# Cross-attention: the product of probabilities and values, one batch per 64-row tile

**Profiler page.** How to read it: one execution, slowest core, us unless ns; L and a number is a source line. 1 busy time by engine, 2 the same in 40 slices (tenths; PEclk the granted TensorE clock), 3 DMA queues, 4 the chain that set the end, 5 groups by cost and what they waited for, 6 DMA issues and landing times. The chain is left out here.

```text
span 4165.4 us, 79657 instructions
## 1 busy us (share of the span) xinstructions
PE 3618.3 (87%) x30240; PEld 3130.8 (75%) x30240; DVE 2521.9 (61%) x4217; ACT 1534.5 (37%) x2753; POOL 1250.8 (30%) x1155
## 2 busy tenths in 40 slices
PE   5888884888887599999999999999999996888886
PEld 4777762555554599998999989999899995676765
DVE  5666643777776355556555565555655554777676
ACT  2433331333333233334333343334333332444443
POOL 1222213656565222222222222222222221333333
PEclk9999997999999799999999999999999998999998
DMA  3111111000000211012101210111110012111110
GB/s 93 38 38 30 33 28 45 15 23 15 23 18 13 71 36 35 30 52 65 36 30 39 62 52 30 38 32 61 51 40 30 30 31 62 31 40 26 35 35 17
DMA packets 203559, 157.02 MB, mean 38 GB/s; under 512 B 85104, under 2 KB 198480, under 8 KB 203216
## 3 DMA queue, kind: packets, MB, share of 16 engines
q1 hardware_dynamic: 194128, 146.52, 12.0%
q10 hardware_dynamic: 9344, 9.31, 0.7%
HBM read 126.43 MB, written 29.36 MB: 37 GB/s over the span
## 5 line engine op out<-in xcount | busy, mean ns | idle before, releaser
L1644 ACT ACTIVATE x_kT<-psum,cols 128x256 f32<-128x256 f32 x512 | 214.7, 471 | 716.0 <-PE psum L1814 716.0
L1601 POOL TENSOR_TENSOR x_pn<-x_sc,x_rs 128x512 f32<-128x512 f32 x128 | 133.7, 1044 | 1000.5 <-DVE x_rs L1761 1000.5
L1905 PE MATMUL psum<-x_pT,x_v 128*128 128x128 f32 x2048 | 244.8, 278 | 71.1 <-DVE x_pT L1780 63.8
L1780 DVE COPY x_pT<-psum 64x256 f32<-64x256 f32 x256 | 108.0, 422 | 322.7 <-PE psum L1891 316.8
L1905 PEld LDWEIGHTS psum<-x_pT,x_v 128*128 128x128 f32 x2048 | 233.5, 192 | 84.9 <-issue 84.9
L1652 ACT ACTIVATE x_qT<-psum,x_bq_scaled 128x256 f32<-128x256 f32 x512 | 214.6, 471 | 165.4 <-PE psum L1814 165.4
L1746 DVE TENSOR_REDUCE x_mx<-psum 128x8 f32<-128x520 f32 x128 | 88.6, 692 | 294.1 <-PE psum L1870 294.1
L159 PE MATMUL psum<-l_wproj,l_act 128*128 128x256 f32 x1024 | 236.7, 391 | 29.7 <-ACT l_act L393 14.9
L159 PEld LDWEIGHTS psum<-l_wproj,l_act 128*128 128x128 f32 x1024 | 196.8, 195 | 72.3 <-ACT l_act L2116 24.0
L843 POOL TENSOR_TENSOR l_m<-l_rT,l_st 128x512 f32<-128x512 f32 x128 | 192.2, 1517 | 138.1 <-issue 87.3
L1814 PE MATMUL psum<-x_ctx_k_lo,x_wk_hi 128*128 128x256 f32 x1024 | 206.3, 283 | 27.8 <-POOL x_ctx_k_lo L1575 27.7
(11 more groups left out here) (268 smaller groups left out, 9227.8 us busy)
## 6 DMA issues: line engine op xcount, KB each, us to landing
l_ctxT<-in_ctxT SPq DMA_DIRECT2D x128, 128.0 KB, 2.7
x_ctxT<-in_ctxT SPq DMA_DIRECT2D x64, 256.0 KB, 2.7
scratch<-l_outt SPq DMA_DIRECT2D x32, 256.0 KB, 2.2
l_x_in<-scratch SPq DMA_DIRECT2D x32, 256.0 KB, 2.8
l_x_res<-scratch SPq DMA_DIRECT2D x32, 256.0 KB, 3.1
x_x_in<-scratch SPq DMA_DIRECT2D x32, 256.0 KB, 3.2
cross_part<-x_outt SPq DMA_DIRECT2D x32, 256.0 KB, 3.9
x_x_res<-cross_part SPq DMA_DIRECT2D x32, 256.0 KB, 3.8
```

Source lines behind the costliest of these rows:

```text
L1601: nc.gpsimd.tensor_tensor(pn[t][:], sc[t][:, :, 0:S], rs[:, t, :].unsqueeze(2).to_broadcast([P, H, S]), ALU.mult).then_inc(p_ready, 1)
L1644: nc.scalar.activation(kT[:, h, :, 0:S], bank(PS, 4 + h // 2, [2, NB, S])[:, h % 2, :, :], ACT.Identity, bias=heads("bk", hs)[:, h:h + 1]) ...
L1905: mm = nc.tensor.matmul(bank(PS, (5, 6, 7, 0)[n], [4, P])[:, h % 4, :], v[:, t, h * HD:(h + 1) * HD], pT[t][:, h, :], start=True, stop=True)
```

**Timings so far.**

- time, median of 3 runs: 4172.41 us (4171.14 to 4188.99)
- the profiled execution: 4167.18 us, span 4165.4 us
- PE busy: 3618.3 us, 87% of the span
- PE weight load busy: 3130.8 us, 75%
- VectorE busy: 2521.9 us, 61%
- ScalarE busy: 1534.5 us, 37%
- GpSimd busy: 1250.8 us, 30%
- the window 2000 to 3400 us: PE busy, granted clock: 1343.25 of 1400 us, 1.00

**Computes.**

```python
def _cross_attention(q_in, kv_in, wq, bq, wk, bk, wv, bv, wo, bo, bias_k, bias_v):
    b, q_len, _ = q_in.shape
    t = kv_in.shape[1]
    qh = (q_in @ wq + bq).reshape(b, q_len, H, K)
    kh = (kv_in @ wk + bk).reshape(b, t, H, K)
    vh = (kv_in @ wv + bv).reshape(b, t, H, K)
    kh = jnp.concatenate([kh, jnp.broadcast_to(bias_k, (b, 1, H, K))], axis=1)
    vh = jnp.concatenate([vh, jnp.broadcast_to(bias_v, (b, 1, H, K))], axis=1)
    scale = jnp.sqrt(jnp.asarray(K, q_in.dtype))
    logits = jnp.einsum('bqhk,bthk->bhqt', qh, kh) / scale
    weights = jax.nn.softmax(logits, axis=-1)
    ctx = jnp.einsum('bhqt,bthk->bqhk', weights, vh).reshape(b, q_len, H * K)
    return ctx @ wo + bo
...
res = x
h = _layer_norm(x, ln1_scale, ln1_offset)
x = res + _cross_attention(h, xf_1, wq1, bq1, wk1, bk1, wv1, bv1, wo1, bo1, bias_k1, bias_v1)
res = x
h = _layer_norm(x, ln2_scale, ln2_offset)
x = res + _cross_attention(h, xf_2, wq2, bq2, wk2, bk2, wv2, bv2, wo2, bo2, bias_k2, bias_v2)
```

**Patch.**

`pT[t]` keeps only the 64 queries of each batch beside its 64 key rows: no zeros, and no memset for them. The product runs per batch: 64 rows of `v` and `pT`, 64 streamed columns, 32 matmuls a trip in place of 16, alternating between the lower and the upper 64 partitions. A bank now holds one batch with all 8 heads, in place of two batches with 4 heads. There are two signals of finished banks in a trip (`o_ps`), one after each tile `t`, in place of four.

```diff
-        pT = [sb(f"pT{t}", [P, H, P]) for t in range(NP)]
+        pT = [sb(f"pT{t}", [P, H, S]) for t in range(NP)]
...
-        o_ps, o_hi, o_lo = (sem(n, NP * NG) for n in ("o_ps", "o_hi", "o_lo"))
+        o_ps, o_hi, o_lo = sem("o_ps", NP), sem("o_hi", NB), sem("o_lo", NB)
...
-            return pT[t][own, hh:H:2, own], bank(PS, 2 * t, [NU, P])[keys, :, own]
+            return pT[t][own, hh:H:2, :], bank(PS, 2 * t, [NU, P])[keys, :, own]
+
+        def attended(n):
+            tok = slice(S * n, S * n + S)
+            return oT[0][:, :, tok], oT[1][:, :, tok], bank(PS, (5, 6, 7, 0)[n], [H, S])
...
-            nc.gpsimd.memset(pT[0][:], 0.0).then_inc(setup, 1)
-            nc.gpsimd.memset(pT[1][:], 0.0).then_inc(setup, 1)
...
             def attended_hi(i, hs):
-                for n in range(NP * NG):
-                    act_e.wait_ge(o_ps, NP * NG * i + n + 1)
-                    t, h = n // NG, n % NG * 4
-                    nc.scalar.copy(oT[0][:, h:h + 4, t * P:(t + 1) * P],
-                                   bank(PS, (5, 6, 7, 0)[n], [4, P])).then_inc(o_hi, 1)
+                for n in range(NB):
+                    act_e.wait_ge(o_ps, NP * i + n // 2 + 1)
+                    hi, _, ps = attended(n)
+                    nc.scalar.copy(hi, ps).then_inc(o_hi, 1)
...
             def attended_lo(i, hs):
-                for n in range(NP * NG):
-                    dve.wait_ge(o_hi, NP * NG * i + n + 1)
-                    t, h = n // NG, n % NG * 4
-                    part = (slice(None), slice(h, h + 4), slice(t * P, (t + 1) * P))
-                    nc.vector.tensor_tensor(oT[1][part], bank(PS, (5, 6, 7, 0)[n], [4, P]),
-                                            oT[0][part].bitcast(F32), ALU.subtract
+                for n in range(NB):
+                    dve.wait_ge(o_hi, NB * i + n + 1)
+                    hi, lo, ps = attended(n)
+                    nc.vector.tensor_tensor(lo, ps, hi.bitcast(F32), ALU.subtract
                                             ).then_inc(o_lo, 1)
...
             def attend(i, hs):
                 pe.wait_ge(v_ready, NP * NG * i + NP * NG)
-                for n in range(NP * NG):
-                    t = n // NG
+                for t in range(NP):
                     pe.wait_ge(pT_ready[t], 4 * i + 4)
-                    if not (isinstance(i, int) and i == LAST) and n < 3:
-                        pe.wait_ge(k_ready, H * (i + 1) + 2 * n + 4)
-                    for h in range(n % NG * 4, n % NG * 4 + 4):
-                        mm = nc.tensor.matmul(bank(PS, (5, 6, 7, 0)[n], [4, P])[:, h % 4, :],
-                                              v[:, t, h * HD:(h + 1) * HD], pT[t][:, h, :],
-                                              start=True, stop=True)
+                    if not (isinstance(i, int) and i == LAST):
+                        pe.wait_ge(k_ready, H * (i + 1) + (6, 8)[t])
+                    for h in range(H):
+                        for b2 in range(2):
+                            own = slice(S * b2, S * b2 + S)
+                            mm = nc.tensor.matmul(attended(2 * t + b2)[2][:, h, :],
+                                                  v[own, t, h * HD:(h + 1) * HD],
+                                                  pT[t][own, h, :], start=True, stop=True)
                     mm.then_inc(o_ps, 1)
```

More of the change, by code:

```diff
@@ L1495, in raw_as, with by_batch @@
             return raw[n % 2][:].rearrange("p (c n) -> p c n", c=(H if n == O else DC))
-        def block_diagonal(t, b2, hh):
+        def by_batch(t, b2, hh):
             own, keys = slice(64 * b2, 64 * b2 + 64), slice(64 * hh, 64 * hh + 64)
-            return pT[t][own, hh:H:2, own], bank(PS, 2 * t, [NU, P])[keys, :, own]
+            return pT[t][own, hh:H:2, :], bank(PS, 2 * t, [NU, P])[keys, :, own]
+        def attended(n):
+            tok = slice(S * n, S * n + S)
+            return oT[0][:, :, tok], oT[1][:, :, tok], bank(PS, (5, 6, 7, 0)[n], [H, S])
         def before_half(ahead):
@@ L1611, in _ @@
             act_e.wait_ge(pr.consts_in, 48)
-            act_e.wait_ge(setup, 4)
+            act_e.wait_ge(setup, 2)
             def weight_hi(n, hs):
@@ L1665, in turned @@
                     for hh in range(2):
-                        dst, src = block_diagonal(1, b2, hh)
+                        dst, src = by_batch(1, b2, hh)
                         nc.scalar.copy(dst, src).then_inc(pT_ready[1], 1)
             def attended_hi(i, hs):
-                for n in range(NP * NG):
-                    act_e.wait_ge(o_ps, NP * NG * i + n + 1)
-                    t, h = n // NG, n % NG * 4
-                    nc.scalar.copy(oT[0][:, h:h + 4, t * P:(t + 1) * P],
-                                   bank(PS, (5, 6, 7, 0)[n], [4, P])).then_inc(o_hi, 1)
+                for n in range(NB):
+                    act_e.wait_ge(o_ps, NP * i + n // 2 + 1)
+                    hi, _, ps = attended(n)
+                    nc.scalar.copy(hi, ps).then_inc(o_hi, 1)
             staggered_halves(act_e, [(1, exps(0)), (1, exps(1)), before_half(2)(extra_keys),
@@ L1688, in _ @@
                                         ).then_inc(setup, 1)
-            dve.wait_ge(setup, 4)
+            dve.wait_ge(setup, 2)
             def weight_lo(n, hs):
@@ L1778, in turned @@
                     for hh in range(2):
-                        dst, src = block_diagonal(0, b2, hh)
+                        dst, src = by_batch(0, b2, hh)
                         nc.vector.tensor_copy(dst, src).then_inc(pT_ready[0], 1)
             def attended_lo(i, hs):
-                for n in range(NP * NG):
-                    dve.wait_ge(o_hi, NP * NG * i + n + 1)
-                    t, h = n // NG, n % NG * 4
-                    part = (slice(None), slice(h, h + 4), slice(t * P, (t + 1) * P))
-                    nc.vector.tensor_tensor(oT[1][part], bank(PS, (5, 6, 7, 0)[n], [4, P]),
-                                            oT[0][part].bitcast(F32), ALU.subtract
+                for n in range(NB):
+                    dve.wait_ge(o_hi, NB * i + n + 1)
+                    hi, lo, ps = attended(n)
+                    nc.vector.tensor_tensor(lo, ps, hi.bitcast(F32), ALU.subtract
                                             ).then_inc(o_lo, 1)
@@ L1807, in _ @@
             pe.wait_ge(pr.consts_in, 48)
-            pe.wait_ge(setup, 4)
+            pe.wait_ge(setup, 2)
             def product3(out, w_parts, x_parts, pick_w, pick_x, chunks):
```

**Effect.** New time over old: 1.0226, so slower.

The changed kernel takes 4267.46 us, the median of 4 runs (4257.77 to 4287.51), against 4171.77 us (4170.24 to 4188.99) of the kernel before: ratio 1.0226, 95% interval 1.0181 to 1.0271. It is slower beyond the noise; whether by more than 2% the interval leaves open. The profiled execution took 4257.77 us, with a span of 4256.0 us; it is the fastest of the four, and its granted clock over the whole span is 0.932, where the slowest, 4287.51 us, has 0.924.

What follows compares the result with a forecast made beforehand. The PE was taken to bound the cross-attention stage. The product was to stay at 3.65 us a trip, with 6 us added for changing back to full tiles: 4176 us, 8 times in 10 between 4130 and 4212.

Steps and rivals of the forecast that it cites:

- The product gains nothing on the PE, since weight loads pace it: Attention product: every instruction still loads 128 weight columns, so 64 instructions take 3.65 us a trip, as 32 did before.
- The loads of two row groups overlap: Attention product: a pair of instructions in two row groups costs about one load, 115 ns, so 57 ns each.
- The way to slower that was named: Attention product: the two groups' loads don't overlap, 7.4 us a trip, 240 us more, 4410 us; no separate chance given.
- The pause ahead is unchanged: PE ahead of the attention product: its 1.22 us pause ends on copies of turned probabilities, which the change doesn't shorten.
- Changing back to full tiles costs 0.1 us: After the attention product: the queries' first load is delayed by an estimated 0.1 us a trip, 6 us over 64.
- The later, paired results cost nothing: Result copies: they come later in pairs, but lo parts (0.69 us each) still finish before the scores need them.
- So only what the product itself costs on the PE can move the time: Cross-attention stage: the PE works nearly without a break in a 30.1 us trip, so only the product's PE time counts.

**Why the prediction was wrong.**

The main cause of the 96 us: the PE's granted clock falls from 1.00 to 0.50 in the attention product of 25 of the 64 trips, for 6.8 us each, and work takes nearly twice as long there (query matmuls start 0.21 us apart in place of 0.12). Such a trip is 3.2 us longer, 80 us in all. It falls because the new product gives each row of the array half the columns in the same time, right behind a pause of 1.22 us. With 128 streamed columns put back into the new product, its tiles and signals kept, the kernel took 4187.6 us in place of 4267.5, at a clock of 1.00. With the pause filled by unneeded matmuls it took 4179.4 us. The old kernel with only the product's streamed columns halved (half of the product is left out) took 4254.4 us.

- **The product gains nothing on the PE, since weight loads pace it: right.** At full clock it took 3.79 us a trip, 3.83 us before. Streaming 128 columns in place of 64 left it at 3.79 us; loading 64 weight columns in place of 128 brought it to 2.08 us. The Trainium skill, page "TensorE: Matmul & The Clock Gate", section "LDWEIGHTS (loading the stationary operand)", says that a load's time goes by its columns and not by its rows. The traces agree: a load of 128 columns has a median of 192 ns with 128 rows and 188 ns with 64.
- **The loads of two row groups overlap: right.** 64 instructions in 3.65 us are 57 ns each, and a full tile's took 114 ns. The row that the prediction took this from, two row groups with 256 streamed columns, shows 105 ns an instruction; that the overlap would go down to 57 ns was inferred. The way to slower that was named, loads one after the other at 7.4 us a trip, didn't happen. Slower came by a way that wasn't named.
- **The pause ahead is unchanged: right as a length, wrong as a thing without effect.** It is 1.22 us in both traces. But it costs more than its length once the work behind it is sparse. (A trip, from one trip's scores to the next, is 31.4 us long and not 30.1 as the prediction had it; 30.1 us is about what the PE is busy in it.)
- **Changing back to full tiles costs 0.1 us: a size that was a little off.** The prediction worked its 0.1 us out from no row (and 4172 + 6 is 4178, not 4176). The first query load starts 3.56 us behind the product's first load before (2618.14 to 2621.70 us), and 3.72 us with 64-row tiles at full clock (2620.78 to 2624.50 us, in the kernel with the pause filled). That is 0.16 us, 10 us over 64 trips in place of 6. The Trainium skill, page "TensorEngine Tiling (Array Packing)", section "Key Properties", says that a change of tiling mode drains the engine. The 0.16 us fits that; that all of it is the drain isn't shown.
- **The later, paired results cost nothing: right.** Only the signals changed, the kernel took 4174.9 us against 4174.0.
- **"So only what the product itself costs on the PE can move the time", and 3.65 us before and after means no change: this is the step that failed.** It took the clock as given. The 3.65 us came from a trip at 1.00, and the sum held for such trips: 31.52 us against 31.36. What the change did to the clock wasn't a term. A trip with a fall took 34.7 us, and its queries, which the change doesn't touch, took their share of that. The range ended at 4212 us, and the measured 4267.5 lies beyond it.

There was a hint in the trace of the kernel before. The product was already paced by loads, so a product in 64-row tiles with half the columns was bound to leave the array half as occupied in the same 3.65 us, behind the longest pause of a trip. That this would bring the clock down no row of that trace showed. The share of time "PE busy" doesn't see it: it is 480 of 500 us in both kernels. The Trainium skill, page "TensorE: Matmul & The Clock Gate", section "What's actually happening", says that the clock is set by how busy the PE has been lately. These runs add that being shown as busy isn't enough: in the slow trip the PE had been busy without a break for 2 us when the clock fell.

What stays open is why only 25 of the 64 trips fall: the trips repeat the same work. Which activity the chip counts can't be read from these runs either. That 64-row tiles alone don't do it is shown: with 64 rows and 128 columns the clock stayed at 1.00, and with 128 rows and 64 columns it fell (0.96). But between these kernels the columns that a row of the array gets and the share of the array in use change together, so the runs don't tell the two apart. Nor do they tell whether filling the pause helped by ending the idle time or by the columns that the extra matmuls stream.

**What to carry to other kernels.**

Ask of a small matmul which of its two halves paces it. If it is the weight load, as in this product, then fewer streamed columns and fewer rows save nothing, and only fewer loaded columns do. Then ask what the change does to the activity of the PE as well as to its time: a stretch that gets sparser behind a pause can cost the clock, and the bill comes in the next step's unchanged matmuls. Read the granted clock in windows of a microsecond or less, since a page slice averages the fall away; and where the PE waits ahead of sparse work, a few unneeded matmuls in the wait can be worth it.

**What the runs showed of the hardware that wasn't expected.**

- Useless work made the kernel faster: 8 instructions more in each of 64 trips, 67.6 us of PE time, and 88 us less in the total (4179.4 us against 4267.5).
- In the changed product, streaming surplus columns that the next matmul overwrites cost no time on the PE (3.79 us either way) and kept the clock up.
- The product's first load starts 0.27 us after the last VectorE copy ends (2617.87 to 2618.14 us before the change). With the pause filled it started after 0.06 us (2620.72 to 2620.78 us). That gives back the 0.16 us of the tile change: the trips were 31.4 us, as before. Why the wait is shorter isn't shown: that kernel has no idle time there, and its wait for the keys stands earlier. With one `nop` more between the wait and the product (the kernel with half of each weight load) it was 0.35 us (2603.79 to 2604.14 us).
- At half clock the new product ran the rest of its 64 instructions at about 0.1 us each (28 loads in 3.17 us), where at full clock they take 57 ns.
